# A four-layer graph attention kernel: the loop over batches written out as straight code

**Profile.** How to read it: one execution, slowest core, us unless ns; L and a number is a source line. 1 busy time by engine, 2 the same in 40 slices (tenths; PEclk the granted TensorE clock), 3 DMA queues, 4 the chain that set the end, 5 groups by cost and what they waited for, 6 DMA issues and landing times. The chain is left out here.

```text
span 3368.4 us, 95783 instructions
## 1 busy us (share of the span) xinstructions
PE 2814.0 (84%) x33037; PEld 1260.4 (37%) x33037; DVE 2823.6 (84%) x8995; ACT 2832.7 (84%) x6066; POOL 139.5 (4%) x329
## 2 busy tenths in 40 slices
PE   4698888888888888888898888888888888889775
PEld 1234343433424343343434334343343434334242
DVE  2488989898897988979898898988979798897866
ACT  0488989899797988979899797988979799898966
POOL 1000000000000000000000000000000000000000
PEclk9999999999999999999999999999999999999986
DMA  0000000000000000000000000000000000000000
GB/s 18 16 23 2 17 12 1 24 5 18 11 17 13 1 18 11 17 12 12 17 2 17 12 17 12 1 18 12 17 12 14 16 2 18 11 2 12 1 11 4
DMA packets 30558, 40.17 MB, mean 12 GB/s; under 512 B 3048, under 2 KB 19824, under 8 KB 30064
## 3 DMA queue, kind: packets, MB, share of 16 engines
q1 hardware_dynamic: 30064, 33.78, 3.1%
HBM read 21.19 MB, written 4.19 MB: 8 GB/s over the span
## 5 line engine op out<-in xcount | busy, mean ns | idle before, releaser
L1063 PE MATMUL bank<-relu_s,slot_w 128*32 128x512 f32 (+3 forms) x16384 | 1278.7, 413 | 121.9 <-ACT relu_s L678 55.7
L678 ACT ACTIVATE relu_s<-y4b,y_biasb 128x512 f32<-128x512 f32 (+12 forms) x1480 | 751.4, 568 | 12.1 <-issue 12.1
L678 ACT ACTIVATE relu_s<-y4a,y_biasa 128x512 f32<-128x512 f32 (+12 forms) x1480 | 747.2, 565 | 0.0
L1063 PEld LDWEIGHTS bank<-relu_s,slot_w 128*32 128x32 f32 x16384 | 362.6, 110 | 767.0 <-issue 354.5
L912 DVE TENSOR_SCALAR relu_s<-y4a,y_biasa 128x512 f32<-128x512 f32 (+10 forms) x1848 | 586.4, 375 | 15.6 <-ACT y_biasa L653 15.6
L912 DVE TENSOR_SCALAR relu_s<-y4b,y_biasb 128x512 f32<-128x512 f32 (+10 forms) x1848 | 587.8, 375 | 12.9 <-issue 12.9
L816 DVE CUSTOM_DVE_ANT_0 ul<-ul,bank 128x512 f32<-128x512 f32 x576 | 391.1, 679 | 98.3 <-ACT ul L735 95.0
L735 ACT ACTIVATE ul<-bank,ci 128x512 f32<-128x512 f32 x576 | 398.5, 692 | 35.4 <-PE bank L1063 34.5
L744 ACT ACTIVATE ul<-ul,nmaxl 128x512 f32<-128x512 f32 x512 | 374.4, 731 | 12.1 <-DVE nmaxl L816 11.7
L1012 DVE SCALAR_TENSOR_TENSOR acc<-ul,rinvl,acc 128x512 f32<-128x512 f32 x448 | 335.6, 749 | 12.2
L1063 PE MATMUL bank<-h_te,h_ak 128*128 128x512 f32 x512 | 297.0, 663 | 16.6 <-DVE score L867 7.9
(11 more groups left out here) (191 smaller groups left out, 3240.8 us busy)
## 6 DMA issues: line engine op xcount, KB each, us to landing
h_ak<-in_adj SPq DMA_DIRECT2D x16, 1024.0 KB, 5.3
x_in<-in_x SPq DMA_DIRECT2D x16, 256.0 KB, 2.8
mask_l<-mask_1a SPq DMA_DIRECT2D x8, 512.0 KB, 3.7
out<-x_out SPq DMA_DIRECT2D x16, 256.0 KB, 2.4
mask_l<-mask_1b SPq DMA_DIRECT2D x8, 512.0 KB, 3.0
wa_quad<-in_L_gnn_Wa SPq DMA_DIRECT2D x16, 0.1 KB
w_sb<-in_L_gnn_W SPq DMA_DIRECT2D x3, 64.0 KB
ak_row<-in_L_gnn_a SPq DMA_DIRECT2D x4, 0.5 KB
```

Source lines behind the costliest of these rows:

```text
L678: s.activation(relu_at(r, h), y4[odd][:, h, GROUP * q:NODES], ACT.Relu, bias=y_bias[odd][:, h, r:r + 1]).then_inc(relu_act, 1)
L1063: return T.matmul(o, l, r, start=start, stop=stop, skip_group_check=True)
```

**Starting point.**

- Median of 3 runs: 3375.98 us
- Profiled execution: 3370.5 us, span 3368.4 us
- PE busy: 2814.0 us, 84%, 33037 instructions
- DVE busy: 2823.6 us, 84%, 8995 instructions
- ACT busy: 2832.7 us, 84%, 6066 instructions
- POOL busy: 139.5 us, 4%
- Instructions in all: 95783
- Instruction fetch (two queues): 4.70 MB and 1.70 MB, 0.6% and 0.2% of the DMA engines
- Granted TensorE clock, mean: 0.951

**Task.**

```python
def step(x, layer):
    return x + layer(jnp.maximum(_layernorm(x), 0.0), adj)

# layer 0: four edge kinds
s_k   = leaky_relu(einsum('bnd,bmd->bnm', h * a_k, h), 0.2)
alpha = softmax(where(adj == k + 1, s_k, -9e15))            # over k
out0  = alpha @ h
# layer 1: 4 heads of 32, a score for each pair of nodes
xh    = (h @ W1) split into heads
e     = einsum('bhijk,hk->bhij', leaky_relu(xh[:, :, :, None] + xh[:, :, None], 0.2), Wa)
out1  = softmax(where(adj > 0, e, -inf)) @ xh
# layer 2: 8 heads, summed and divided by 8;  layer 3: one head, elu
e     = leaky_relu(s1[i] + s2[j] (+ bias))
out   = softmax(where(adj > 0, e, -9e15)) @ (h @ W)
```

**Modification.** All 18 periods are written out with a plain Python loop, so the batch number is a constant everywhere. Every wait then has a constant, every DMA address is a constant, and there is no jump. The helpers lose their branches for a batch number in a register. The stage functions that a period calls, their order and their buffers are as they were.

```diff
@@ use_before
-        if not isinstance(batch, int) or 0 <= batch + later < BATCH:
+        if 0 <= batch + later < BATCH:
             return which, later
@@
 def since(engine, semaphore, value):
-    if not isinstance(value, int) or value > 0:
+    if value > 0:
         engine.wait_ge(semaphore, value)
@@ build
-        def periods(engine, period):
-
-            period(-1, 1)
-            period(0, 0)
-            period(1, 1)
-            period(2, 0)
-            with engine.Fori(0, (BATCH - 4) // 2) as i:
-                period(2 * i + 3, 1)
-                period(2 * i + 4, 0)
-            period(BATCH - 1, 1)
-            period(BATCH, 0)
+        def periods(period):
+
+            for b in range(-1, BATCH + 1):
+                period(b, b % 2)
 
         def has(b, later):
-            return not isinstance(b, int) or 0 <= b + later < BATCH
+            return 0 <= b + later < BATCH
@@ each of the five engines
-            periods(pe, period)
+            periods(period)
```

More of the change, by code:

```diff
@@ L522, in period @@
                     hand_mask(b - 1, 1 - odd)
-            periods(sp, period)
+            periods(period)
             store(BATCH - 1)
@@ L609, in period @@
                 merged(chains)
-            periods(pool, period)
+            periods(period)
         @block.scalar
@@ L771, in period @@
                 merged(chains)
-            periods(act, period)
+            periods(period)
         @block.vector
@@ L1054, in period @@
                 merged(chains)
-            periods(dve, period)
+            periods(period)
         @block.tensor
```

**Effect.** Run time went down by 1.5%.

The straight kernel takes 3323.91 us (median of 4 runs, 3322.73 to 3329.04) against 3375.06 us before: 51.2 us less, a ratio of 0.9852 with a 95% interval of 0.9835 to 0.9869. The predicted time was 3338 us with a range of 3320 to 3358 us.

What follows compares the result with a forecast made beforehand. No engine is full; hand-overs of small tiles between ScalarE, VectorE and TensorE set the pace. Straight periods promised 33 to 39 us, jumps plus register work; 38 us off 3375.98 us gave 3338 us, range 3320 to 3358 us.

Steps and rivals of the forecast that it cites:

- The control: Already straight periods of batches 1 and 2: 197.64 us store to store against 200.92 us looped, a gain of 39 us.
- The fear that the early periods were fast only because the pipeline was not yet steady: Early straight periods are quick only before the pipeline's steady phase; part of the not-faster case, about 3376 us.
- The five jumps: Jumps back between loop iterations: all engines stop at once, 2.3 to 3.9 us each, 11 to 20 us gained without them.
- The rest: Looped periods: remaining 15 to 28 us of gain from removing register instructions ahead of waits, inferred from the difference.
- The strongest way to no gain: Fetching never-repeated code stops engines elsewhere as long as jumps did: about 3376 or 3385 us; within 0.2% 0.05, slower 0.03.

**Why the prediction was right, and where it was not.**

The main cause is the supply of TensorE's instructions. The looped kernel let TensorE run out of instructions, inside its runs of 128 small matmuls (those of `y_row` and `p_t`) and at each jump back; straight code does so far less. By the profile's rows these stops fell from 55.4 to 16.7 us, 38.7 us, where 51.2 us were gained. That TensorE waits for its code there is seen in the trace: in the straight kernel 20 of its 21 stops over 0.2 us end 1.23 to 1.55 us after a packet of the queue that carries TensorE's code. By runs: with nothing changed in the looped kernel but that TensorE's code lay 184 instructions further on, behind 92 matmuls of one column, it took 3355.4 against 3372.8 us, 17.4 us less; with nothing changed but that the jumps were announced ahead, 3361.4 us, 11.4 us less; with both, 29.7 us less, and every jump and register instruction still in place.

- **The control was right, and a little too slow.** The prediction took a period of the kernel before that was already straight, 197.64 us from store to store, as the measure for the 12 looped ones at 200.92 us. The straight kernel runs them in 196.9 us. The fear that the early periods were fast only because the pipeline was not yet steady was unfounded: the pace holds to the end. The term was mis-sized by 0.75 us a period, 9 us in 12. The control period itself held a stop of 2.08 us in such a run, which is 1.23 us in the straight kernel; this is part of the reason that the gain was 51 and not 38 us. The total is a difference of two measured periods, so it could come out right although part of the cause was named wrongly; the control's own stop comes after the same 95 matmuls in both kernels, and no run shows what made it 0.85 us shorter in one.
- **The five jumps, put at 11 to 20 us.** Their stops are in the rows with 19.4 us on TensorE, 12.1 us on ScalarE and 12.9 us on VectorE. Announced ahead, they fell to 7.7, 0.2 and 1.4 us and the kernel by 11.4 us, but the stops in TensorE's small runs fell as well, from 36.0 to 27.1 us; with four of the five jumps gone it fell by 18.4 us, part of which belongs to code that came to lie elsewhere. Both fit the size, and no run has the jumps alone.
- **The rest, 15 to 28 us, put down to register instructions ahead of waits.** This step failed. Moving TensorE's code gave 17.4 us with every register instruction kept, so the larger part of this rest is where the code lies. With ScalarE alone looped the kernel took 3328.2 us and with VectorE alone 3327.6 us, 4 to 8 us of the gain each, one jump included. In a stretch of 400 us of the looped kernel, register instructions on both engines ran while an earlier instruction computed: the gap to the next one was -0.10 and -0.08 us in the median whether none or up to three stood in between. (By the prediction's own terms, a gain of 33 to 39 us less 11 to 20 us, this rest is 13 to 28 us.)
- **The strongest way to no gain, that straight code stops at other places for as long, was the right fear with the wrong size.** The straight kernel does stop in the middle of such runs, 15.0 us in all. The loop met the borders between packets at nearly the same places in each of its six iterations, and three of the eight runs of its body lay badly (0.8 to 2.9 us each); in the straight code the borders fell at other places from run to run, and 13 of 64 runs stopped.

Of the supply itself the trace of the straight kernel shows this. A packet of queue 8 holds 16,384 bytes, and there are 256.3 instructions of TensorE for each; one of the other queue holds 8,192 bytes, and there are 127.9 instructions of the other four engines for each (18,803 of them and 147 packets). In the kernel before, TensorE stood 3.93 us at the first jump back, ScalarE 2.25 us and VectorE 2.56 us. Nor did TensorE's instructions always come ahead of their use elsewhere: it stood 2.69 us inside one run of short matmuls, and 36.0 us in all of them.

What stays open: the rows of stops are not shares of the time. With the code moved, the stops in the small runs and at the jumps fell by 18.6 us and the time by 17.4 us; with the jumps announced, by 20.6 and 11.4 us. Of the 51.2 us, 12.5 us (51.2 - 38.7) are not in these rows. Stops of the same kind in TensorE's largest group of matmuls, 11.9 us before and 6.7 us after, are 5.2 us of that, and TensorE's busy time is 11.7 us lower as well. The loops of the other engines can have a share: two pairs of kernels with the same code on TensorE, and the other four engines looped or straight, differ by 10.2 and 7.7 us. TensorE's register instructions can have one too: with TensorE alone looped, moved and announced, the kernel was 13.8 us behind straight code, but its stops at the jumps were 13.8 us above as well (and those in the runs 2.2 us below), so that no run separates the two.

**What to carry to other kernels.**

A gap that the profile puts down to "issue", in the middle of a run of short instructions on one engine, is worth counting out. In the straight kernel such gaps came at one place of the 256 instructions that a packet of TensorE's code holds, and ended 1.2 to 1.6 us after a packet of the instruction queue: the engine was waiting for its program. Moving the code by 184 instructions told more than taking instructions out, since it left all else as it was. The loop repeated three unlucky places in its iterations; the stops in the small runs fell from 36.0 to 15.0 us with the code written out, and to 13.9 us with the jump announced and the body moved. What is measured for "loop against straight code" holds for this layout alone.

**What the runs showed of the hardware that was not expected.**

- Ninety-two matmuls of one column put ahead of everything made this kernel 17.4 us faster, by where the rest of TensorE's program came to lie.
- In the straight kernel a run of 128 matmuls of 33 columns takes 1.3 to 1.4 us when its code is there (the last one 2.0 us). Of the 23 with the border of a packet in their last third 13 stopped, for up to 2 us: those that reached it at most 0.95 us after the packet's end. At a border earlier in the run no stop was seen there, but with the code moved one came after 53 of the 128.
- TensorE went on 1.2 to 1.6 us after the end of the packet that it waited for, in every stop inside such a run, looped or straight.
- An announced jump costs ScalarE 0.2 us in place of 2.25 us or more, and TensorE 1.36 us in place of 3.93 us at the first jump; where TensorE's code had been moved by 182 instructions as well, the announcement left it standing for 3.23 us, and the packet that it waited for began 0.16 to 0.41 us behind the jump. Why was not tried.
